# A two-layer decoder: in layer 1, the two batches of a pair shifted against each other by half a pair

**Trace summary.** One profiled execution on the slowest core, in us unless ns is written; L12 is line 12 of the kernel. 1 busy time (PEld: TensorE's weight loads), 2 busy tenths in 40 slices (PEclk: granted clock), 3 DMA queues, 4 the chain that ended last, 5 costly groups with the idle time before them and its releaser, 6 DMA issues. The chain is left out here.

```text
span 1094.8 us, 21448 instructions
## 1 busy us (share of the span) xinstructions
PE 902.2 (82%) x8004; PEld 698.5 (64%) x8004; DVE 758.9 (69%) x2889; ACT 461.0 (42%) x1264; POOL 196.2 (18%) x262
## 2 busy tenths in 40 slices
PE   7989979978976569999928778978689786998788
PEld 5867657756754447767715556756577665866567
DVE  3566787787688532342247995799868996779955
ACT  3143343334324132421204663656554663556635
POOL 3201140141131310110033102040021402110020
PEclk9988999998987769999968889998999898997999
DMA  8340010030000425736221000010000100000000
GB/s 280 119 165 20 20 48 22 1 127 20 1 9 6 123 68 164 240 117 186 72 63 35 7 2 1 20 41 3 1 1 21 40 3 1 1 21 2 2 1 20
DMA packets 42312, 57.32 MB, mean 52 GB/s; under 512 B 7202, under 2 KB 35409, under 8 KB 41952
## 3 DMA queue, kind: packets, MB, share of 16 engines
q1 hardware_dynamic: 36272, 40.67, 11.8%
q0 software_dynamic: 5248, 14.69, 4.1%
q10 hardware_dynamic: 688, 0.59, 0.2%
HBM read 45.97 MB, written 11.53 MB: 53 GB/s over the span
## 5 line engine op out<-in xcount | busy, mean ns | idle before, releaser
L1896 PE MATMUL bank<-xnT_b,l_expert_w 128*128 128x256 f32 x512 | 114.7, 381 | 3.7 <-ACT xnT_b L1632 3.7
L1896 PEld LDWEIGHTS bank<-xnT_b,l_expert_w 128*128 128x128 f32 x512 | 95.8, 190 | 16.9 <-ACT xnT_b L1632 4.7
L1848 PE MATMUL bank<-identf,kept 128*128 128x128 f32 x384 | 70.5, 334 | 29.3 <-DVE kept L2022 29.1
L627 ACT ACTIVATE probs<-bank,nmax 128x256 f32<-128x256 f32 x128 | 59.4, 473 | 80.9 <-DVE nmax L1101 80.9
L1669 ACT ACTIVATE exps<-bank,nmax_b 128x256 f32<-128x256 f32 (+7 forms) x256 | 75.8, 383 | 32.7 <-DVE shared L2009 32.5
L1848 PEld LDWEIGHTS bank<-identf,kept 128*128 128x128 f32 x384 | 54.1, 171 | 43.1 <-DVE kept L2022 42.6
L1338 PE MATMUL bank<-rowsT,w 128*128 128x320 f32 x256 | 75.4, 455 | 0.0
L2022 DVE SCALAR_TENSOR_TENSOR kept<-bank,top,exps 128x256 f32<-128x256 f32 (+7 forms) x256 | 73.0, 351 | 2.8 <-ACT exps L1669 2.7
L2009 DVE MATCH_REPLACE8 shared<-top,bank 128x256 f32<-128x256 f32 (+7 forms) x256 | 73.9, 296 | 0.0
L1302 ACT ACTIVATE hid<-bank,b 128x320 f32<-128x320 f32 x64 | 33.7, 527 | 94.4 <-PE bank L1338 94.4
L1632 ACT ACTIVATE shared<-bank 128x512 f32<-128x512 f32 x96 | 56.4, 597 | 39.3 <-PE bank L1848 38.8
(11 more groups left out here) (246 smaller groups left out, 1960.7 us busy)
## 6 DMA issues: line engine op xcount, KB each, us to landing
w<-in_L_ffn_w SPq DMA_DIRECT2D x16, 1024.0 KB, 8.4
patch<-in_ctxT SPq DMA_DIRECT2D x8, 512.0 KB, 3.5
patch<-in_ctx POOLq DMA_DIRECT2D x8, 512.0 KB, 5.3
slots<-zeros POOLq DMA_DIRECT2D x8, 320.0 KB, 9.2
l_expert_w<-in_L_ffn_expert_wT SPq DMA_DIRECT2D x1, 2048.0 KB, 10.6
rows<-slots SPq DMA_DIRECT2D x8, 256.0 KB, 3.4
expert_rows<-outr SPq DMA_DIRECT2D x8, 256.0 KB, 2.3
y_dram<-y SPq DMA_DIRECT2D x8, 256.0 KB, 2.2
```

The source lines that it names most:

```text
L627: act.activation(probs[h][:, j, :], bank[h][j // 2][:, (j % 2) * S:(j % 2 + 1) * S], ACT.Exp, bias=nmax[h][:, ch, j:j + 1], scale=XD ** -0 ...
L1848: last = pe.transpose(bank[h][q][:, n * P:(n + 1) * P], kept[h][:, o:o + P], identf[:, :])
L1896: last = pe.matmul(bank[h][e % 3][:, o * S:(o + 1) * S], g["expert_w"][:, k, e * D + o * P:e * D + (o + 1) * P], xnT[h][:, k * S:(k + 1) * ...
```

**Starting point.**

| | before |
|---|---|
| median of 3 runs | 1094.54 us (1090.3 to 1100.34) |
| the profiled execution, its time | 1096.66 us |
| the profiled execution, its span | 1094.8 us |
| TensorE matmul busy | 902.2 us (82%) |
| VectorE busy | 758.9 us (69%) |
| ScalarE busy | 461.0 us (42%) |
| GpSimd busy | 196.2 us (18%) |

**Computes.**

```python
x = x + y_of_layer0_experts            # two gathered rows per token, weighted
# attention: 16 heads of 16, rotary q and k, causal
scores = q @ k.T / 4 ; scores = where(tril, scores, -inf)
attn = softmax(scores)
thresh = top_k(attn, 13).values[-1]    # keep the 13 largest of each row
attn = attn * (attn >= thresh) ; attn = attn / attn.sum(-1)
x = x + (attn @ v) @ Wo
# patches: a decaying scan over the context's rows, picked by position
x = x + rmsnorm(layernorm(x)) @ W_in.T + b_in + depool[plug]
# dense mixture: every expert for every row, gates from the batch's mean row
h = layernorm(x)
gates = softmax of the two largest of (h.mean(rows) @ gate_w.T + gate_b)
x = x + sum_e gates[e] * gelu(h @ expert_w[e].T + expert_b[e])   # 8 experts
```

**Change tried.** The second batch of a pair (b1) runs half a pair behind the first (b0). In the loop's body, b1's head groups 0 and 1 alternate with b0's groups 2 and 3. Then b0's rows after attention run beside b1's groups 2 and 3, b0's experts beside b1's rows after attention, and b1's experts beside the entry and head groups 0 and 1 of the next pair's first batch (a0). The next pair's queries, keys, values and transposes all go through bank 3 of their half. Ahead of the loop the first batch does its groups 0 and 1 alone, and after the last body nothing follows. The gathered rows of pairs 1 to 3 are combined on GpSimd (four multiplications and two additions for a batch) instead of VectorE, and one pair earlier. The signals that were cleared after each pair now count on, so those clears and their waits are gone. The wait for the stores of layer 0's expert rows moves from the end of that stage to layer 1's gather. ScalarE's order follows the same interleaving and isn't shown.

The shared parts:

```diff
+def gather(pool, g, b):
+
+    h = b[1]
+    for t in range(TB):
+        for k in range(2):
+            pool.indirect_dma_start(
+                out=g["got"][h][:, 2 * t + k, :], out_offset=None, in_=g["expert_rows"],
+                in_offset=bass.IndirectOffsetOnAxis(ap=g["choice_row"][:, tile_of(b) + t, k:k + 1], axis=0),
+                bounds_check=NE * CAP - 1, oob_is_err=False).then_inc(g["got_in"].sems[h], 16)
...
-            for h in range(2):
-                sp.wait_ge(*out_sent((PAIRS - 1, h)))
```

GpSimd in layer 1:

```diff
+            for h in range(2):
+                pool.wait_ge(*g["out_sent"]((PAIRS - 1, h)))
+            for h in range(2):
+                gather(pool, g, (0, h))
...
+            def combine(b):
+
+                i, h = b
+                x = x_all[:, tile_of(b):tile_of(b) + TB, :]
+                pool.wait_ge(*got_in(b))
+                for t in range(TB):
+                    for k in range(2):
+                        pool.tensor_tensor(got[h][:, 2 * t + k, :], got[h][:, 2 * t + k, :],
+                                           choice_w[:, tile_of(b) + t, k:k + 1].broadcast_to([P, D]), ALU.mult).then_inc(scaled.sem, 1)
+                pool.wait_ge(*scaled((i - 1, h)))
+                both = got[h][:, :, :].rearrange("p (t k) d -> p t k d", k=2)
+                pool.tensor_tensor(x, x, both[:, :, 0, :], ALU.add).then_inc(comb.sem, 1)
+                pool.wait_ge(*comb((i - 1, h), 1))
+                pool.tensor_tensor(x, x, both[:, :, 1, :], ALU.add).then_inc(comb.sem, 1)
...
+            def body(i, has_later):
+                B, after, later = pairs(i)
+                for b in B:
+                    picked(b)
+                if has_later:
+                    for b in later:
+                        gather_rows(b)
+                    for b in later:
+                        combine(b)
+                for b in B:
+                    depool_bias(b)
+                for b in B:
+                    power(N5, b)
+                    plus_depool(b)
+                    power(N6, b)
+                if has_later:
+                    for b in later:
+                        power(N4, b)
+
+            for h in range(2):
+                power(N4, (0, h))
+            for h in range(2):
+                gather_rows((1, h))
+            for h in range(2):
+                combine((1, h))
+            for h in range(2):
+                power(N4, (1, h))
+            for i in range(PAIRS):
+                body(i, i < PAIRS - 2)
```

TensorE in layer 1; `turn_kept`, `scores`, `weighted`, `heads_back` and the rest are the statements of before as functions:

```diff
+            def next_heads(b, gr):
+
+                if gr:
+                    pe.wait_ge(*qkT_r(b, gr))
+                else:
+                    pe.wait_ge(*gl_r((b[0] - 1, b[1])))
+                turn_heads_in(b, gr, 3)
...
+            def first_scores(b):
+
+                pe.wait_ge(*e_r((b[0] - 1, b[1])))
+                scores(b, 0)
+
+            def body(i, has_after, has_later):
+                (b0, b1), (a0, a1), (l0, l1) = pairs(i)
+
+                turn_kept(b1, 0)
+                patch_states(b0)
+                scores(b1, 1)
+                weighted(b1, 0)
+                heads_back(b1, 0)
+                turn_kept(b0, 2)
+                patch_states(b1)
+                scores(b0, 3)
+                weighted(b0, 2)
+                heads_back(b0, 2)
+                turn_kept(b1, 1)
+                picked_states(b0)
+                scores(b1, 2)
+                weighted(b1, 1)
+                heads_back(b1, 1)
+                turn_kept(b0, 3)
+                picked_states(b1)
+                weighted(b0, 3)
+                heads_back(b0, 3)
+
+                if has_after:
+                    next_queries_keys(a0, 0)
+                turn_heads(b0)
+                out_projection(b0)
+                turn_kept(b1, 2)
+                if has_after:
+                    next_queries_keys(a0, 1)
+                scores(b1, 3)
+                weighted(b1, 2)
+                turn_normed(N5, b0, 2)
+                heads_back(b1, 2)
+                in_projection(b0)
+                if has_after:
+                    next_values(a0)
+                turn_normed(N6, b0, 0)
+                expert(b0, 0)
+                if has_after:
+                    pe.wait_ge(*v_r(a0))
+                gate_logits(b0)
+                turn_kept(b1, 3)
+                expert(b0, 1)
+                weighted(b1, 3)
+                expert(b0, 2)
+                heads_back(b1, 3)
+
+                if has_after:
+                    next_queries_keys(a1, 0)
+                expert(b0, 3)
+                turn_heads(b1)
+                expert(b0, 4)
+                out_projection(b1)
+                if has_after:
+                    next_queries_keys(a1, 1)
+                expert(b0, 5)
+                if has_after:
+                    next_heads(a0, 0)
+                turn_normed(N5, b1, 2)
+                expert(b0, 6)
+                in_projection(b1)
+                if has_after:
+                    next_heads(a0, 1)
+                expert(b0, 7)
+                if has_after:
+                    next_heads(a0, 2)
+                turn_normed(N6, b1, 0)
+                if has_after:
+                    next_values(a1)
+                    next_heads(a0, 3)
+
+                expert(b1, 0)
+                if has_after:
+                    pe.wait_ge(*v_r(a1))
+                gate_logits(b1)
+                if has_later:
+                    next_rows(l0)
+                if has_after:
+                    first_scores(a0)
+                expert(b1, 1)
+                if has_later:
+                    pe.wait_ge(*N4["xts"](l0))
+                elif has_after:
+                    pe.wait_ge(*qkT_r(a0))
+                turn_back(b0)
+                expert(b1, 2)
+                if has_after:
+                    next_heads(a1, 0)
+                expert(b1, 3)
+                if has_after:
+                    turn_kept(a0, 0)
+                    next_heads(a1, 1)
+                    scores(a0, 1)
+                    weighted(a0, 0)
+                expert(b1, 4)
+                if has_after:
+                    heads_back(a0, 0)
+                    next_heads(a1, 2)
+                expert(b1, 5)
+                if has_after:
+                    next_heads(a1, 3)
+                expert(b1, 6)
+                if has_later:
+                    next_rows(l1)
+                expert(b1, 7)
+                if has_after:
+                    turn_kept(a0, 1)
+                    scores(a0, 2)
+                    weighted(a0, 1)
+                    first_scores(a1)
+                if has_later:
+                    pe.wait_ge(*N4["xts"](l1))
+                elif has_after:
+                    pe.wait_ge(*qkT_r(a1))
+                turn_back(b1)
+                if has_after:
+                    heads_back(a0, 1)
+
...
+            b = (0, 0)
+            turn_kept(b, 0)
+            scores(b, 1)
+            weighted(b, 0)
+            heads_back(b, 0)
+            turn_kept(b, 1)
+            scores(b, 2)
+            weighted(b, 1)
+            heads_back(b, 1)
+            for i in range(PAIRS):
+                body(i, i < PAIRS - 1, i < PAIRS - 2)
```

VectorE in layer 1:

```diff
+            def step(b, gr):
+                first_maxima(b, gr)
+                replaced(b, gr)
+                second_maxima(b, gr)
+                kept_out(b, gr)
+
+            def body(i, has_after, has_later):
+                (b0, b1), (a0, a1), (l0, l1) = pairs(i)
+                x0, x1 = xt(b0), xt(b1)
+
+                first_maxima(b1, 0)
+                if i:
+                    output((i - 1, 1))
+                replaced(b1, 0)
+                second_maxima(b1, 0)
+                kept_out(b1, 0)
+                step(b0, 2)
+                step(b1, 1)
+                step(b0, 3)
+
+                first_maxima(b1, 2)
+                replaced(b1, 2)
+                attention_rows(b0)
+                second_maxima(b1, 2)
+                kept_out(b1, 2)
+                add_attention(b0)
+                stats_for_patches(b0)
+                if has_after:
+                    rope(a0, 0)
+                norm_apply(dve, x0, xn, mv, rstd, N5, b0)
+                first_maxima(b1, 3)
+                replaced(b1, 3)
+                after_patches(b0)
+                second_maxima(b1, 3)
+                norm_apply(dve, x0, xn, mv, rstd, N6, b0)
+                kept_out(b1, 3)
+                pooled_rows(b0)
+                if has_after:
+                    rope(a0, 1)
+                gate_tops(b0)
+                gate_weights(b0)
+
+                accumulate(b0, 0)
+                attention_rows(b1)
+                accumulate(b0, 1)
+                add_attention(b1)
+                stats_for_patches(b1)
+                accumulate(b0, 2)
+                norm_apply(dve, x1, xn, mv, rstd, N5, b1)
+                if has_after:
+                    rope(a1, 0)
+                accumulate(b0, 3)
```

(174 more changed lines are left out.)

911 lines of the change are left out of this document (414 added, 497 removed).

**After the run.** The kernel now needs 2.7% more time.

The changed kernel took 1124.74 us (median of 4 runs, 1121.4 to 1129.19) beside 1095.99 us for the kernel before: a ratio of 1.0268, 95% interval 1.0202 to 1.0334. It is slower by about 29 us; a gain of 15 us was forecast.

What follows compares the result with a forecast made beforehand. VectorE bounds attention steps, TensorE the rest of a body: 11 us saved on each of three pairs, 10 on the last body, 2 on the hand-over, 14 back. Net about -31, halved for queue risk: 1079 us, range 1050 to 1101.

Steps and rivals of the forecast that it cites:

- The three bodies of the loop: Layer 1's loop: a period of 117 us instead of 128, so 11 us saved on each of three pairs.
- the four alternating steps: Attention steps where both batches alternate: still bound by VectorE, 4 x 7.94 = 32 us.
- b0's tail: First batch's output projection to first expert: 14.3 us stretched by two steps of b1 and more to about 28 us.
- the remaining 57 us: Rest of a body after b0's tail: TensorE, with 48 of 105.9 us done, works on nearly without a gap.
- a period of 117 us: One loop body: 115 to 121 us, say 117, instead of 128 us for a pair.
- TensorE's clock would rise in denser work: Attention stretch: the clock of 0.89 should rise, taking a little off TensorE's remaining 57 us.
- the last body would save 10 us: End of layer 1: about 10 us saved, since one batch's experts alone end it.
- the lone start: Start of layer 1: two steps of one batch alone take about 13 us each instead of 8.
- waiting for GpSimd: Ahead of the two lone steps: waiting for GpSimd's combining costs a few us, within 14 us given back.
- the hand-over: Between the layers: a shorter hand-over gives 2 us.
- The way to the other side: Mixed stretches: in-order waits for bank 3 and ScalarE's copies keep the period at 124 us or more; 1100 us.

**Why it came out slower.**

**The main cause.** The three bodies of the loop were to save 33 us and took 3.4 us more, because two of a pair's eight attention steps lost the partner that filled their waits. (b0 and b1 are the two batches of a pair, a0 and a1 those of the next; a body runs from b1's first step to a1's.) In the kernel before, VectorE worked on one half while TensorE and ScalarE transposed, copied and formed the other half's next scores; a step took 7.94 us and VectorE was never idle in it. In the changed kernel a0 does its groups 0 and 1 while the other half's three banks hold b1's experts, so no scores are ready there, and VectorE waits for the same half's transposes, copies and scores. These two steps took 33.8, 32.0 and 34.2 us in the bodies and 21.0 us ahead of the loop, 121.1 us in all where eight such steps took 63.5. Of the 57.6 us more, VectorE was idle for 32.5; the other 25.1 is work, of b1's experts above all, that stood elsewhere in a pair before. So the rest of the bodies got 49.0 us shorter, but a body as a whole took 130.7, 129.3 and 128.4 us where a pair had taken 128.6, 127.7 and 128.7.

Two runs show that no engine's amount of work sets this stretch. With half of the experts' product left out it took 31.3 us instead of 32.0 in the same body. With the experts moved out from among the two steps it took 29.2 us, though VectorE was busy for only 16.0 of them. A third shows what the missing scores of the other half cost: with the experts out of the way and these scores formed ahead of the two steps, it took 20.6 us, 8.6 us less. TensorE's granted clock was 0.57 and 0.55 in the last two, so the clock doesn't explain their difference; in the changed kernel it was 0.92. There a second part comes in, work of other batches that stands ahead of a0's in the queues of TensorE and ScalarE. In the chain of waits through the 32.0 us it makes up about 11 us, by these lines above all (two of b1's experts, and two table loads on ScalarE):

```profile
855.37 1.92 PE bank L1995 x8
...
857.95 1.74 PE bank L1995 x8
...
860.57 1.28 ACT L1690
...
864.65 1.28 ACT L1735
```

That the lost partner is worth all of the 29 us is not shown. When the other half's scores were formed ahead, the kernel with the steps apart went only from 1149.47 to 1142.89 us, within the noise, because the other half's step then waited for transposes that stood behind the two steps in TensorE's queue.

**What came on top.** ScalarE switches between the tables of Exp and Gelu 22 times instead of 16. Without any switch the changed kernel gained 14.8 us and the kernel before 4.6, so they account for about 10 of the 29 us, a rough figure. These 10 us lie within the bodies and the last pair, not beside them. The start of layer 1 got 8.9 us longer, because GpSimd's combining (11.9 us for the second pair) stands ahead of the first step; with that pair combined on VectorE the start was 4.6 us shorter, and the other 4.3 us were not followed. The two steps ahead of the loop, counted above, add 21.0 us to the whole, which the last pair should have given back: it has two steps fewer, but took 118.3 us where the whole last pair took 118.5 before. It has nothing after it to overlap with, and its two batches go through tail and experts one after the other, as the chain of waits of the changed kernel shows (b0's output projection and first expert, b1's output projection and first expert, and its last six):

```profile
1042.04 3.78 PE bank L1969 x8
...
1061.11 3.78 PE bank L1995 x8
...
1079.69 1.74 PE bank L1969 x8
...
1096.76 3.78 PE bank L1995 x8
...
1104.13 10.38 PE bank L1995 x48
```

**The prediction, point by point.**

- That the four alternating steps would stay bound by VectorE and take 32 us: right. They took 32.6 us (744.24 to 776.86), with VectorE busy throughout.
- That b0's tail would take about 28 us: it took 24.9 us (776.9 to 801.8), with VectorE busy for 22.45 of 24 us. Here the overlap works.
- That TensorE, with 48 of its 105.9 us done by then, would do the remaining 57 us "nearly without a gap", for a period of 117 us: this is the step that failed. The rest took 71.8 us (801.77 to 873.58). Two things were wrong in it, of about equal size. TensorE had done only 40.5 us by then (21.9 in the four steps, 18.6 in the tail), so that 64.1 us were left and not 57. And it stood idle for 7.7 us, 4.5 of them in a0's two steps: the stretch was added up as TensorE's work, while its second part follows a chain through VectorE, TensorE and ScalarE in one half. The sum priced a step without a partner for the start (13 us), but not in every body, where the same two steps stand.
- That TensorE's clock would rise in denser work: it didn't. The granted clock was 0.92 over the body of 129 us, 0.93 over the 128 us of a pair before, and the experts' matmuls in them took 417 ns in the mean instead of 381.
- That the last body would save 10 us: it saved 0.3. The sum also counted the two steps ahead of the loop only by what they take above 8 us each, 10 us in all. As the last pair, with two steps fewer, got no shorter, their whole 21.0 us came on top.
- That the lone start would cost 13 us a step: 12.8 us and 8.2 us, since b1's scores were ready by the second. That waiting for GpSimd would cost "a few us": 8.9 us.
- That the hand-over would give 2 us: about 1 us; as the only change it measured a ratio of 0.998 (0.995 to 1.002).
- The way to the other side that was named, a period of 124 us or more through waits in the in-order queues, is what happened, at 128 to 131 us; that waits for the shared bank had a part in it no run singles out. The price of 1100 us that went with it was too low, by the longer bodies, the last pair and the start.

The Trainium skill, page "Perfetto Trace Analysis", section "Optimization Strategy", says that a kernel with several regimes of different busiest engines may gain from interleaving those regimes. This case agrees only in part: undoing one of the overlaps cost 25 us (1149.47 against 1124.74 us), but with all of them a body took 129.5 us in the mean where a pair had taken 128.3. On the page "ScalarE activation tables: per-element evaluation and per-set limits", section "What a function is on this engine", the Trainium skill says that functions of different sets are one table load of 1283 ns apart; the traces here show that duration for each load.

**What to carry to other kernels.**

Adding up each engine's busy time gives a floor; before interleaving two stages, follow one unit of work through its engines and ask who fills its waits. Two halves that alternate already hide each other's hand-overs, and a shift that puts other work in the partner's place takes that away, all the more when the other work holds the buffers that the partner needs. A pipeline of four passes also pays for its fill, its drain and the table switches that the mixture adds, so they belong into the sum from the start.

**What the runs showed of the hardware that was not expected.**

- Layer 0, the same instructions in the same order, ended at 546.4 us in the profiled run of the changed kernel and at 557.7 us in that of the kernel with the two steps behind the experts. A difference between two traces has to be taken from an event that both share just ahead of the change.
- TensorE's clock fell after short waits in stretches that were meant to be dense. In the changed kernel TensorE was busy for 2.88 of 4 us ahead of one of b1's experts and then ran at a granted clock of 0.50, its level of 1.2 GHz, before it came back. These windows show it (start:end, length, busy time and count of PE, PEld, DVE, ACT, POOL, then PEclk, DMA share and GB/s):

```profile
837.00:841.00 4.00, 2.88 (x72) 2.69 (x73) 1.95 (x8) 2.37 (x5) 0.63 (x1) 0.82 0.02 6
841.00:845.00 4.00, 4.00 (x35) 3.14 (x19) 3.44 (x19) 1.32 (x4) 0.00 (x0) 0.50 0.00 0
845.00:849.00 4.00, 4.00 (x21) 3.58 (x20) 3.79 (x19) 3.94 (x11) 0.00 (x0) 0.82 0.10 34
849.00:853.00 4.00, 3.57 (x23) 2.46 (x22) 3.90 (x14) 3.60 (x9) 0.00 (x0) 1.00 0.12 37
```

- VectorE got slower beside GpSimd. While GpSimd combined the second pair's rows (from 577.37 us on), VectorE rotated queries and keys. The same operation on a tile of the same shape took 0.69 us ahead of that and up to 1.64 us during it, as the timeline of the changed kernel shows; with that combining on VectorE each of the four took 0.69 us. So moving work to GpSimd also lengthened what VectorE had left there.

```profile
575.20 0.69 DVE L2250 TENSOR_TENSOR shared<-shared,exps 128x512 f32<-128x512 f32 x1
...
581.47 1.64 DVE L2250 TENSOR_TENSOR shared<-shared,exps 128x512 f32<-128x512 f32 x1
```
